# A recommendation tower on one core: the order of the three partial products inside a group of features

**Trace summary.** The page is one execution under the profiler, slowest core; times in us unless marked ns, Lnnn a source line. Parts: engine busy times, 40 slices in busy tenths (PEclk is TensorE's granted clock), DMA queues, the critical chain, the costliest instruction groups (busy, mean ns, idle before and its releaser), DMA issues.

```text
span 592.5 us, 7905 instructions
## 1 busy us (share of the span) xinstructions
PE 534.6 (90%) x2576; PEld 481.2 (81%) x2576; DVE 350.6 (59%) x1165; ACT 234.1 (40%) x717; POOL 415.7 (70%) x438
## 2 busy tenths in 40 slices
PE   0648999999999999999999999999999999996796
PEld 0638888898888988898889888888898889885584
DVE  2654748374674938375673938476584837466353
ACT  2644243352615244251624344261524335261341
POOL 5777777777777777777777777777777777777100
PEclk9987999999999999999999999999999999999699
DMA  7682121222222122122112212221121222111000
GB/s 241 218 260 73 53 54 50 54 54 53 51 54 54 50 54 55 51 52 53 54 52 53 51 52 54 54 55 53 51 54 54 55 53 54 50 54 49 19 0 2
DMA packets 19581, 37.83 MB, mean 64 GB/s; under 512 B 7781, under 2 KB 8805, under 8 KB 19541
## 3 DMA queue, kind: packets, MB, share of 16 engines
q0 software_dynamic: 13824, 28.34, 18.2%
q1 hardware_dynamic: 5428, 8.73, 4.4%
q10 hardware_dynamic: 288, 0.26, 0.2%
HBM read 37.30 MB, written 0.01 MB: 63 GB/s over the span
## 4 chain that ended last, share of the span: by engine, by line
PE 54%; POOL 27%; issue 10%; DVE 4%; DMA 3%; ACT 2%; POOLq 0%; ACTq 0%; DVEq 0%
POOL emb L204 27%; PE ps_acc L230 12%; PE ps_acc L231 10%; PE ps_acc L232 10%; PE ps_gram L255 7%; PE ps_acc L267 5%; PE ps_t L217 4%; PE ps_late L311 3%; DVE g_buf L493 2%; DVE g_buf L499 1%; DMA emb<-in_tbl,idx_first 1%; DMA emb<-in_tbl,idx 1%; PE ps_late L304 1%; DMA idx_first<-in_ids 1%; PE ps_late L263 1%
## 5 line engine op out<-in xcount | busy, mean ns | idle before, releaser
L204 POOL DMA_INDIRECT emb<-in_tbl,idx x405 | 388.2, 959 | 123.4 <-issue 121.6
L230 PE MATMUL ps_acc<-w_hi,emb_x 128*128 128x512 f32 x432 | 202.4, 469 | 1.2 <-DVE emb_x L483 1.2
L493 DVE COPY g_buf<-ps_gram 32x112 f32<-32x112 f32 x512 | 138.4, 270 | 71.3 <-PE ps_gram L255 61.9
L231 PE MATMUL ps_acc<-w_lo,emb_x 128*128 128x512 f32 x432 | 175.0, 405 | 0.0
L232 PE MATMUL ps_acc<-w_hi,emb_x 128*128 128x512 f32 x432 | 174.1, 403 | 0.0
L483 DVE TENSOR_TENSOR emb_x<-ps_t,emb_x 128x512 fp32r<-128x512 f32 (+1 forms) x112 | 74.5, 666 | 154.4 <-ACT emb_x L396 154.4
L435 ACT ACTIVATE g_buf<-ps_gram 32x112 f32<-32x112 f32 x512 | 130.7, 255 | 82.0 <-PE ps_gram L255 76.7
L230 PEld LDWEIGHTS ps_acc<-w_hi,emb_x 128*128 128x128 f32 x432 | 130.9, 303 | 8.9 <-DVE emb_x L483 4.7
L396 ACT ACTIVATE emb_x<-ps_t 128x512 fp32r<-128x512 f32 (+1 forms) x112 | 63.8, 584 | 182.8 <-PE ps_t L217 182.5
L231 PEld LDWEIGHTS ps_acc<-w_lo,emb_x 128*128 128x128 f32 x432 | 133.7, 309 | 2.1
L232 PEld LDWEIGHTS ps_acc<-w_hi,emb_x 128*128 128x128 f32 x432 | 131.7, 305 | 1.0
(11 more groups left out here) (27 smaller groups left out, 129.6 us busy)
## 6 DMA issues: line engine op xcount, KB each, us to landing
g_buf<-in_W_top SPq DMA_DIRECT2D x27, 256.0 KB, 4.2
emb<-in_tbl,idx POOLq DMA_INDIRECT x405, 2.5
w_cols<-in_W_top SPq DMA_DIRECT2D x1, 512.0 KB
w<-in_W_top SPq DMA_DIRECT2D x1, 512.0 KB
emb<-in_tbl,idx_first POOLq DMA_INDIRECT x27, 3.9
w_cols<-in_W_top SPq DMA_DIRECT2D x1, 222.0 KB
idx<-in_ids SPq DMA_DIRECT2D x1, 216.0 KB, 6.2
b_rows<-in_b_top ACTq DMA_DIRECT2D x1, 128.0 KB, 3.7
```

Source lines behind the costliest of these rows:

```text
L204: pool.indirect_dma_start(out=emb[:, f * D:(f + 1) * D], out_offset=None, in_=tables[f], in_offset=bass.IndirectOffsetOnAxis(ap=rows, axis ...
L230: pe.matmul(acc, emb_part(0, f), w_hi[:, f, :], start=(f == 0), stop=False)
L231: pe.matmul(acc, emb_part(0, f), w_lo[:, f, :], start=False, stop=False)
L493: last = dve.tensor_copy(target, source)
```

**Starting point.**

| what | us |
|---|---|
| time, median of 3 runs (lowest to highest) | 592.48 (591.92 to 592.84) |
| the profiled execution: its own time | 594.42 |
| the profiled execution: its span | 592.5 |
| TensorE matmuls busy | 534.6 (90%) |
| GpSimd busy | 415.7 (70%) |
| VectorE busy | 350.6 (59%) |
| ScalarE busy | 234.1 (40%) |

**Reference program.**

```python
e = jnp.stack([tbl_0[ids[:, 0]], ..., tbl_26[ids[:, 26]]], axis=1)      # 2048 x 27 x 128
interactions = jnp.einsum('bfd,bgd->bfg', e, e)
z = jnp.concatenate([e.reshape(B, -1), interactions[:, _TRIU_I, _TRIU_J]], axis=1)
h = jnp.concatenate([z, dense_ctx], axis=1)                             # 2048 x 3823
h = jnp.maximum(h @ W_top1 + b_top1, 0.0)                               # 512 wide
h = jnp.maximum(h @ W_top2 + b_top2, 0.0)                               # 256 wide
y = h @ W_top3
```

**Modification.** Only `multiply_group` changes: groups 0 to 3 of all tiles but the last. The group now waits for its high parts alone, multiplies the high parts of all its features with both halves of the weights, then waits for the low parts and multiplies those. The number of matmuls and their operands are the same, as are the semaphores that are counted up. `multiply`, for features 16 to 26 and for the last tile, is untouched.

```diff
             def multiply_group(t, g):
+
+                if g == 0 and t >= 2:
+                    pe.wait_ge(s_h1, t - 1)
+                pe.wait_ge(s_emb_hi, NG * t + g + 1)
+                if t == 0:
+                    pe.wait_ge(s_w_lo, GROUPS[g][-1] + 1)
+                acc = ps_acc[:, t % 2, :]
                 for f in GROUPS[g]:
-                    multiply(t, f)
+                    pe.matmul(acc, emb_part(0, f), w_hi[:, f, :], start=(f == 0), stop=False)
+                    pe.matmul(acc, emb_part(0, f), w_lo[:, f, :], start=False, stop=False)
+                pe.wait_ge(s_emb_lo, NG * t + g + 1)
+                for f in GROUPS[g]:
+                    last = pe.matmul(acc, emb_part(1, f), w_hi[:, f, :], start=False, stop=False)
+                last.then_inc(s_emb_mm, 1)
```

**Outcome.** The edit cost 0.58% of the run time.

The changed kernel takes 595.79 us (median of 9 runs, 593.92 to 597.86) against 592.54 us for the kernel before beside it (10 runs, 591.44 to 593.54). The ratio is 1.0058, with a 95% interval of 1.0042 to 1.0074: slower by 0.6%, or 3.25 us.

A forecast was written before the change was run, and what follows sets the result against it. The prediction took GpSimd's chain of gathers to bound the kernel, with TensorE nearly as long. TensorE's gain of about 3 us would go into waiting for gathers, so the sum was 0 us: 592.4 us, range 591.4 to 593.3 us.

The forecast's parts named there:

- 80% for no change: Whole kernel's time: within 0.2% of the kernel before, chance 0.80; faster by over 0.2% 0.12, slower by over 0.2% 0.08.
- the gathers set the end, and the tail behind them stays: GpSimd's gather chain: runs to 550.7 us and sets the end; some 41 us behind the last gather stay as they are.
- TensorE gains some 0.2 us per tile: Head of a group on TensorE: the wait for low parts goes, some 0.2 us per tile, over 15 tiles about 3 us.
- it would spend the gain waiting for the gathers: TensorE, waiting for gathered rows: what it gains is spent there, so the sum at the end is 0 us.
- the gathers' own time of 33.7 us per tile would stay: GpSimd's 27 gathers per tile: 0.946 us each, 1.25 us with the pause, make 33.7 us per tile, which stays.
- The way to a slower time that was named, about 601 us from a pipeline emptied at the second wait: Middle of a group on TensorE: estimated 0.2 us for each of 60 groups, 12 us; slower by over 0.2% had chance 0.08.

**Why the prediction was wrong.**

The prediction was 592.4 us with 80% for no change; 595.79 us was measured. Point by point:

**That the gathers set the end, and the tail behind them stays: right.** The last gather starts 3.3 us later and the span is 3.1 us longer; the part behind it is 41.8 us before and 41.6 us after.

**That TensorE gains some 0.2 us per tile: right.** The spacing of the tiles, read at the add, goes from 33.62 to 33.36 us, until TensorE has caught up. The wait for low parts at the head of a group is gone.

**That it would spend the gain waiting for the gathers: right as far as it goes.** TensorE's wait for gathered rows between 300 and 540 us went from 1.0 us to 5.1 us.

**That the gathers' own time of 33.7 us per tile would stay: wrong, and this is the step that failed.** In the profile of the changed kernel the 27 gathers of a tile take 34.05 to 34.62 us from tile 3 to tile 14. The kernel before had 33.72 to 33.78 us only in the tiles in which nothing is held, and 34.2 us on the mean of all. The 33.7 us came from the median of 946 ns for one gather; the maximum of 1699 ns stood beside it, and the page of the kernel before gives the mean, 959 ns (us busy, mean ns of one; then idle time):

```profile
L204 POOL DMA_INDIRECT emb<-in_tbl,idx x405 | 388.2, 959 | 123.4 <-issue 121.6
```

A gather that starts while VectorE runs the 729-element add with both inputs in SBUF is held by it, up to 0.78 us, and ends 0.8 us after the add's end. When the add runs is set by TensorE's pace, so a quicker TensorE does reach the gathers, through VectorE.

**The main cause of the 3.25 us:** the change moves this add against the gathers so that it holds more of them. Of 14 adds from tile 2 on, 13 hold a gather where six did. With the add's second input taken from PSUM, so that it holds none (and no longer gives the sum that is wanted), the changed kernel took 589.19 us and the kernel before 589.75 us: nothing is left of the loss. The new order is not needed for the loss either: the kernel before in its old order, with one matmul per tile left out in the fourth group, took 595.67 us against 592.34 us. A matmul left out where TensorE then only waits for VectorE left the spacing at 33.6 us and the time at 591.80 us. And the changed kernel with 760 elements more for VectorE to copy in tiles 1 to 14, which put the add between two gathers in the later tiles, took 592.14 us.

In all eight profiles, of the two kernels and of three variants of each, GpSimd's pause between two gathers stays 0.30 to 0.32 us, and from the start of the first gather to the start of the last it is 538.2 to 538.9 us plus the holds. So the holds can be added up and set beside the times (holds over 0.03 us; each profile is one execution, each time a median):

| kernel | time, us | held by the add, us | held in all, us |
|---|---|---|---|
| changed, the add with one input from PSUM | 589.19 | 0 | 2.8 |
| before, the add with one input from PSUM | 589.75 | 0 | 3.2 |
| before, one matmul less per tile where TensorE then waits | 591.80 | 3.1 | 6.1 |
| changed, VectorE copies 760 elements ahead of the add | 592.14 | 3.4 | 6.8 |
| before | 592.54 | 3.5 | 6.5 |
| changed, VectorE copies 420 elements ahead of the add | 595.43 | 5.0 | 8.4 |
| before, one matmul less per tile in the fourth group | 595.67 | 5.9 | 9.9 |
| changed | 595.79 | 4.6 | 9.0 |

**Why a gain of 0.25 us per tile turns into a loss.** A gather and its pause take 1.25 us. 27 of them are 33.76 us, 0.1 to 0.15 us more than the old spacing of the adds: the add drifts through the gathers, and in the profile of the old order with a matmul left out where TensorE then waits, every third add from tile 4 to tile 13 holds one. 26 gathers are 32.5 us, and with 0.85 us of holds they make 33.36 us, the new spacing. So an add that holds a gather meets the next one at the same place a tile later. In the changed kernel the adds of tiles 4, 5 and 6 meet their gathers at 0.13, 0.02 and 0.05 us and hold them 0.63, 0.75 and 0.72 us; with smaller holds behind them, beside VectorE's other instructions with two SBUF inputs, they lose some 0.75 to 0.9 us each up to the next add. From tile 7 on TensorE waits for the gathers, the add stands 0.47 to 0.62 us ahead of a gather, and each tile is held 0.16 to 0.31 us by it. That the holds keep themselves in place is worked out from these numbers, and one profile bears it out: in the changed kernel with the add's second input from PSUM the spacing is as short, 33.34 to 33.39 us, but nothing is held, and from tile 4 to tile 8 the gather starts 0.07, 0.44, 0.79, 0.04 and 0.39 us into the add, a new place each time.

**The way to a slower time that was named, about 601 us from a pipeline emptied at the second wait: wrong.** The matmul behind the wait starts 0.24 us after the one ahead of it, the pace inside the group, at 58 of 60 such waits in the changed kernel; the other two, in the first tile, are 0.39 and 0.43 us. One of them:

```profile
132.84 0.40 PE L245 MATMUL ps_acc<-w_hi,emb_x 128*128 128x512 f32 x1
133.08 0.40 PE L246 MATMUL ps_acc<-w_lo,emb_x 128*128 128x512 f32 x1
133.32 1.11 PE L249 MATMUL ps_acc<-w_hi,emb_x 128*128 128x512 f32 x4
134.27 0.60 PE L217 MATMUL ps_t<-ident,emb 128*128 128x128 f32 x4
```

Four low products fill 133.32 to 134.27 us, 0.24 us each.

**What stays open** is how the 3.25 us divide. Between the two profiles, whose spans are 3.1 us apart, the add's own holds from tile 2 on account for 1.0 us, the other holds there for 0.2 us, those of the first two tiles for 1.3 us (there the gathers also meet VectorE's two-input work on the weights), and the first gather's later start for 0.8 us; the stretch behind the last gather is 0.3 us shorter. So in this pair the add by itself is a third of the loss, though with its holds taken away all of it went. The holds of the first two tiles were 1.5 to 2.1 us in four profiles of the old order and 1.9 to 2.9 us in four of the new one; part may be the change's, and these few do not settle it. The first gather started at 4.4 to 6.0 us in the old order and at 4.7 to 6.1 us in the new one, which shows no effect of the change.

**What to carry to other kernels.**

Where one engine's unbroken chain sets the end, look at the spread of its durations and not at the median alone, and find what runs beside the long ones: here the maximum of 1.70 us against 0.95 us, in the profile before any change, led to the cause. A saving on an engine off that chain is not free of effect if it moves work that the chain can collide with. The remedy is in the collision: with one input of the add in PSUM both orders came out 0.4% below the kernel before, though in that experiment the sum itself was no longer the one wanted.

**What the runs showed of the hardware.**

An indirect gather issued by GpSimd is held by a VectorE float32 `tensor_tensor` with two SBUF inputs: it ends 0.81 to 0.83 us after the add's end in 52 cases, and is 1.72 us long at worst and not 0.95 us. Two other VectorE instructions with two SBUF inputs do the same in the kernel before: a gather that starts 0.09 us into the third layer's `scalar_tensor_tensor` of 256 elements (0.43 us) takes 1.15 us, one that starts 0.33 us into a weight subtraction of 512 elements (0.69 us) takes 1.18 us, and both end 0.82 us after it. With one input in PSUM none of 20 gathers under the add was held. VectorE's transpose of 1792 elements, 3.70 us long with one SBUF input, did not hold the gathers under it: in the kernel before one runs from 365.15 to 368.85 us, and the three gathers that start under it, at 365.46, 366.70 and 367.96 us, take 0.94 to 0.95 us. The Trainium skill, "GPSIMD Engine Reference", in its section "Key points", names VectorE instructions in a 2-port mode or with two SBUF inputs as those that contend with GpSimd; these runs show the second kind, for a gather that GpSimd issues.
